# Last mixture of a fused kernel: raw rows of X that carry their norm, logits from centred weights, results scattered straight to the output

**Profile.** The page is one execution under the profiler, slowest core; times in us unless marked ns, Lnnn a source line. Parts: engine busy times, 40 slices in busy tenths (PEclk is TensorE's granted clock), DMA queues, the critical chain, the costliest instruction groups (busy, mean ns, idle before and its releaser), DMA issues. The chain is left out here.

```text
span 1097.7 us, 32356 instructions
## 1 busy us (share of the span) xinstructions
PE 938.4 (85%) x12720; PEld 709.1 (65%) x12720; DVE 754.9 (69%) x1651; ACT 596.6 (54%) x1231; POOL 377.3 (34%) x415
## 2 busy tenths in 40 slices
PE   4689998988889998999976689999978999976993
PEld 2457775455666764677754566679835777755992
DVE  4678786646888857888857676657487888761443
ACT  2656565653556654666646675246654676612561
POOL 5033320425333211333200003846723326064442
PEclk8899999989999999999999799999989999967996
DMA  8499980000000000000020001123310112111225
GB/s 248 134 334 322 290 208 3 1 7 5 2 2 3 3 2 1 2 2 3 3 92 1 1 3 57 45 62 91 99 34 17 35 32 68 50 37 54 71 72 170
DMA packets 82013, 73.12 MB, mean 67 GB/s; under 512 B 7600, under 2 KB 77168, under 8 KB 81872
## 3 DMA queue, kind: packets, MB, share of 16 engines
q1 hardware_dynamic: 76656, 61.49, 20.2%
q0 software_dynamic: 4544, 9.36, 2.5%
q10 hardware_dynamic: 672, 0.27, 0.1%
HBM read 24.42 MB, written 46.46 MB: 65 GB/s over the span
## 5 line engine op out<-in xcount | busy, mean ns | idle before, releaser
L1591 ACT ACTIVATE P_t<-ps_pt 128x512 f32<-128x512 f32 x256 | 146.0, 596 | 137.3 <-PE ps_pt L1914 132.3
L1928 PE MATMUL psT<-VB,P_t 128*64 128x18 f32 x4096 | 165.9, 214 | 26.9 <-ACT P_t L1591 19.9
L1928 PEld LDWEIGHTS psT<-VB,P_t 128*64 128x64 f32 x4096 | 140.4, 137 | 66.0 <-ACT P_t L1591 48.6
L956 DVE TENSOR_REDUCE mx<-ps_sc 128x16 f32<-128x1024 f32 x128 | 150.1, 1215 | 16.7 <-PE ps_sc L1902 16.6
L1914 PE MATMUL ps_pt<-cst,work 128*128 128x128 f32 x1024 | 151.5, 281 | 0.0
L967 DVE TENSOR_TENSOR work<-ps_sc,mx 128x1024 f32<-128x1024 f32 x128 | 150.2, 1215 | 0.0
L1554 ACT ACTIVATE work<-work 128x1024 f32<-128x1024 f32 x128 | 128.2, 1048 | 34.3 <-DVE work L967 34.0
L1914 PEld LDWEIGHTS ps_pt<-cst,work 128*128 128x128 f32 x1024 | 112.2, 142 | 5.5 <-ACT work L1554 1.5
L640 POOL TENSOR_TENSOR kbh<-KT,cst 128x512 f32<-128x512 f32 x64 | 65.2, 1039 | 140.2 <-PE ps_sc L1902 107.0
L640 POOL TENSOR_TENSOR rt<-KT,cst 128x512 f32<-128x512 f32 x64 | 65.5, 1044 | 117.5 <-PE ps_sc L1902 117.4
L763 POOL DMA_INDIRECT ys_dram<-work,to_row x78 | 76.4, 979 | 73.0 <-DVE to_row L1446 38.5
(11 more groups left out here) (333 smaller groups left out, 1658.4 us busy)
## 6 DMA issues: line engine op xcount, KB each, us to landing
xs_dram<-slots SPq DMA_DIRECT2D x1, 17160.0 KB, 57.7
xs_dram<-slots SPq DMA_DIRECT2D x1, 17028.0 KB, 123.0
QT<-ys_dram SPq DMA_DIRECT2D x8, 512.0 KB, 6.1
work<-xs_dram SPq DMA_DIRECT2D x39, 65.0 KB, 1.9
work<-xs_dram SPq DMA_DIRECT2D x39, 64.5 KB, 1.9
VB<-L_ffn_W1b_in SPq DMA_DIRECT2D x8, 258.0 KB, 2.6
ctxT<-ctxT_in SPq DMA_DIRECT2D x4, 512.0 KB, 6.9
X<-x_in SPq DMA_DIRECT2D x4, 512.0 KB, 8.0
```

What stands on the lines that cost most here:

```text
L956: v.tensor_reduce(mx4[:, :, HPR * t:HPR * t + HPR], sc[:, :, HPR * t:HPR * t + HPR], AX.X, ALU.max).then_inc(max_ready, 1)
L1591: act.activation(P_t[:, 512 * c:512 * c + 512], ps_pt[:, 512 * (c % 2):512 * (c % 2) + 512], ACT.Copy).then_inc(p_evac, 1)
L1928: mm = pe.matmul(psT[64 * b:64 * b + 64, 144 * t + 18 * g:144 * t + 18 * g + 18], P_t[:, at:at + 64], VB[:, UNIT * u + 2 * t + b, g, :, :] ...
```

**Old kernel.**

| what | value |
|---|---|
| median of 3 runs | 1104.2 us (1101.93 to 1104.84) |
| profiled execution: time, span | 1099.49 us, 1097.7 us |
| busy: PE, DVE, ACT, POOL | 85%, 69%, 54%, 34% of the span |
| attention 3, first scores to last projection | 829.7 to 966.8 us |
| routing and scatter behind it | to 1003.1 us |
| expert loop | 1003.1 to 1079.2 us |
| results back, add, store | to 1097.7 us |

**Computes.**

```python
x = x + _L3_xcond_ref(_layernorm(x), ctx, ctx, tau, delta, ...)
x = x + _L3_ffn_ref(_layernorm(x), Wr, br, W1, b1, W2, b2)

def _L3_ffn_ref(x, Wr, br, W1, b1, W2, b2):   # 8 experts, 128 -> 512 -> 128
    logits = xf @ Wr.T + br
    expert_idx = jnp.argmax(logits, axis=-1)
    h = relu(einsum('td,efd->etf', xf, W1) + b1[:, None, :])
    y = einsum('etf,edf->etd', h, W2) + b2[:, None, :]
    return y[expert_idx, arange(T)]
```

**Change tried.** The last mixture works on rows of X itself. X gets three more columns for each tile (`x_rows`, 131 columns): the row number, and 1/deviation and -mean/deviation, which `newton` writes there. So nothing has to be normalised before the scatter. The router's weights are centred once, early in the second mixture (one matmul, one DVE operation); the logits of raw rows with centred weights are then scaled by 1/deviation and get the bias (`keep_logits`, two operations where there was one). `normalise_rows` on ACT is gone, and `turn_pair` turns tiles of X and waits for no norm. `PAIR_AT` goes from 5 to 3, so that 15 pairs lie within the attention, and the groups are 12, 8, 4, 4, 4 tiles, of which three are placed in the steps 10, 14 and 16, one in step 17, and only the last four tiles in `last_groups`. POOL scatters twelve tiles (not eight) in the steps 12 to 15 and copies no row numbers.

In the expert loop DVE normalises each loaded tile (`normalise_tile`, one slot ahead) and adds b2 to the raw row (`e_res`), and the result of the second matmul is added to that instead of b2. The scatter goes to the output itself, with a bounds check that drops the rows of padding. The reading back, the last additions and the stores are gone.

```diff
-        X = sb("X", [128, TILES, D])
+        x_rows = sb("x_rows", [128, TILES, D + 3])
+        X = x_rows[:, :, 0:D]
+        row_rstd, row_nmr = x_rows[:, :, D + 1], x_rows[:, :, D + 2]
-        ROW = [D + 2, D + 1]
+        ROW = [D + 2, D + 3]
...
-        GROUP_TILES = [[(8 * q, 8) for q in range(GROUPS)], [(0, 8), (8, 12), (20, 4), (24, 4), (28, 4)]]
+        GROUP_TILES = [[(8 * q, 8) for q in range(GROUPS)], [(0, 12), (12, 8), (20, 4), (24, 4), (28, 4)]]
-        KEEP_AT, BEST_AT, RANK_AT = {8: 0, 14: 1, 16: 2}, {9: 0, 15: 1, 17: 2}, {10: 0, 16: 1}
-        PAIR_AT, PAIRS = 5, 13
+        KEEP_AT, BEST_AT, RANK_AT = {8: 0, 12: 1, 14: 2, 16: 3}, {9: 0, 13: 1, 15: 2, 17: 3}, {10: 0, 14: 1, 16: 2}
+        PAIR_AT, PAIRS = 3, 15
...
 # SP
+                if m == 1:
+                    return
-            for q in range(4):
-                sp.wait_ge(x_updated, TILES * 7 + 8 * q + 8)
-                sp.dma_start(ov[:, 8 * q:8 * q + 8, :], X[:, 8 * q:8 * q + 8, :]).then_inc(stored, 16)
-            sp.wait_ge(stored, 64)
...
 # POOL
-                    if l == 3 and u in (12, 13, 14):
-                        scatter(1, 0, 3 * (u - 12), min(3 * (u - 12) + 3, 8))
+                    if l == 3 and u >= 12:
+                        scatter(1, 0, 3 * (u - 12), 3 * (u - 12) + 3)
-                        pool.tensor_copy(rows_of_x[1][:, ts, D], row_no[:, ts]).then_inc(numbered, 1)
-                        pool.wait_ge(numbered, q + 2)
+                        pool.indirect_dma_start(out_rows, row, y, None, bounds_check=TOK - 1,
+                                                oob_is_err=False).then_inc(rows_out[i], 16)
...
 # DVE
+                v.tensor_tensor(lg, psT[:, at:at + NE * n]..., row_rstd[...]..., ALU.mult).then_inc(logits_kept, 1)
+                v.wait_ge(logits_kept, 2 * q + 1)
+                v.tensor_tensor(lg, lg, rb[...]..., ALU.add).then_inc(logits_kept, 1)
...
-                v.wait_ge(group_norm, 16)
-                for t in range(30, TILES):
-                    v.tensor_scalar(rows_of_x[1][:, t, 0:D], X[:, t, :], rstd[:, t:t + 1], nmr[:, t:t + 1], ...)
-                for q in (3, 4):
-                    keep_logits(q); best_of(1, q); rank_of(1, q, rank_at(q)); place(1, q)
+                keep_logits(4); best_of(1, 4); rank_of(1, 4, rank_at(4)); place(1, 4)
...
+                def normalise_tile(k):
+                    x = rows_at(k)
+                    v.wait_ge(tile_loaded[k % 4], loads(1, k))
+                    wait_reuse(v, e_turned, before + k - 1)
+                    v.tensor_scalar(tile_xn[k % 2], x[:, 0:D], x[:, D + 1:D + 2], x[:, D + 2:D + 3], ALU.mult, ALU.add).then_inc(e_scaled, 1)
...
                         v.tensor_copy(w_tile[s][:, 0:cols], wv[:, bass.ds(expert(j) * cols, cols)]).then_inc(e_weights, 1)
+                    if m == 1 and live(0):
+                        if k + 1 < tiles:
+                            normalise_tile(k + 1)
+                        v.wait_ge(e_scaled, before + k + 1)
+                        x = rows_at(k)[:, 0:D]
+                        v.tensor_tensor(x, x, b2_all[:, bass.ds(expert(j) * D, D)], ALU.add).then_inc(e_res, 1)
...
                         v.tensor_tensor(ys[b // 4 % 2][:, 128 * c:128 * c + 128], psO[b % 2][:, 0:128],
-                                        b2_all[:, bass.ds(expert(c) * D, D)], ALU.add).then_inc(e_y, 1)
+                                        rows_at(b)[:, 0:D], ALU.add).then_inc(e_y, 1)
...
 # ACT
-                def normalise_rows(first, last):
-                    act.wait_ge(group_norm, 2 * (first // 4) + 2)
-                    for t in range(first, last):
-                        act.activation(rows_of_x[1][:, t, 0:D], X[:, t, :], ACT.Identity, ...).then_inc(row_norm, 1)
...
 # PE
                 def turn_pair(p):
-                    pe.wait_ge(row_norm, 2 * p + 2)
-                        mm = pe.transpose(psY[:, 128 * t:128 * t + 128], rows_of_x[1][:, 2 * p + t, 0:D], ident)
+                        mm = pe.transpose(psY[:, 128 * t:128 * t + 128], X[:, 2 * p + t, :], ident)
...
+                    pe.matmul(psP[1][:, 0:NE], ones128[:, :], rw[:, 1, :], start=True, stop=True).then_inc(w_summed, 1)
...
-                            pe.wait_ge(tile_loaded[k % 4], loads(m, k))
+                        x = by_row(xl[k // 4 % 2], 0)[:, j, 0:D] if m == 0 else tile_xn[s]
+                        pe.wait_ge(e_scaled, before + k + 1)
```

More of the change, by code:

```diff
@@ L214, in build @@
         sc2 = [work[1][:, CHUNK * i:CHUNK * i + CHUNK] for i in range(2)]
-        xl = [work[1][:, 2 * CHUNK + TPC * (D + 2) * i:2 * CHUNK + TPC * (D + 2) * (i + 1)] for i in range(2)]
+        xl = [work[1][:, 2 * CHUNK + TPC * (D + 3) * i:2 * CHUNK + TPC * (D + 3) * (i + 1)] for i in range(2)]
         th = [xl[i][:, 0:CHUNK] for i in range(2)]
@@ L267, in build @@
         xs_dram = [nc.dram_tensor(f"xs_dram{m}", [XS_ROWS, ROW[m]], F32).ap() for m in range(2)]
+        out_rows = out.rearrange("b s d -> (b s) d")
         ys_dram = nc.dram_tensor("ys_dram", [SLOTS * 128 + TOK, D], F32).ap()
@@ L973, in values @@
                     v.wait_ge(pv_ready, n + 1)
-                    if l == 3 and u + 1 in KEEP_AT:
-                        keep_logits(KEEP_AT[u + 1])
-                    if l == 3 and u + 1 in RANK_AT:
-                        rank_of(1, RANK_AT[u + 1], rank_at(RANK_AT[u + 1]))
+                    if u < UNITS - 1:
+                        keep_and_rank(u + 1)
                     v.reciprocal(rden[:, :], o[:, :, E]).then_inc(rden_ready, 1)
@@ L983, in values, with keep_and_rank @@
                                     rden[:, :].unsqueeze(2).broadcast_to([128, 2 * H, E]), ALU.mult).then_inc(ots_ready, 1)
+                    if u == UNITS - 1:
+                        keep_and_rank(u + 1)
+                def keep_and_rank(u):
+                    if l == 3 and u in KEEP_AT:
+                        keep_logits(KEEP_AT[u])
+                    if l == 3 and u in RANK_AT:
+                        rank_of(1, RANK_AT[u], rank_at(RANK_AT[u]))
                 def mix_registers(u):
@@ L1034, in attention @@
                         four_variances(7)
-                        rank_of(1, 2, rank_at(2))
-                        place(1, 2)
+                        rank_of(1, 3, rank_at(3))
+                        place(1, 3)
                         four_norms(7)
@@ L1091, in last_groups @@
             def last_groups():
-                v.wait_ge(group_norm, 16)
-                for t in range(30, TILES):
-                    v.tensor_scalar(rows_of_x[1][:, t, 0:D], X[:, t, :], rstd[:, t:t + 1], nmr[:, t:t + 1],
-                                    ALU.mult, ALU.add).then_inc(row_norm_v, 1)
-                for q in (3, 4):
-                    keep_logits(q)
-                    best_of(1, q)
-                    rank_of(1, q, rank_at(q))
-                    place(1, q)
+                keep_logits(4)
+                best_of(1, 4)
+                rank_of(1, 4, rank_at(4))
+                place(1, 4)
             def dispatch():
@@ L1445, in expert_step @@
                         wait_reuse(v, rows_out[i], outs_ahead(m, k))
-                        v.tensor_tensor(to_row[i][:, 0:j + 1], by_row(xl[i], m)[:, 0:j + 1, D], spare_row[:, k - j:k + 1],
-                                        ALU.max).then_inc(row_nos, 1)
+                        numbers = by_row(xl[i], m)[:, 0:j + 1, D]
+                        if m == 0:
+                            v.tensor_tensor(to_row[i][:, 0:j + 1], numbers, spare_row[:, k - j:k + 1], ALU.max).then_inc(row_nos, 1)
+                        else:
+                            v.tensor_scalar(to_row[i][:, 0:j + 1], numbers, float(NOWHERE), None, ALU.add).then_inc(row_nos, 1)
                     if live(0):
```

135 lines of the change are left out of this document (66 added, 69 removed).

**Estimate beforehand.** Limits: PE in the expert loop, POOL behind the attention, a DMA chain at the end. End -15.3, attention -3.3, scatter -17.5, loop +5 make -31.1 us: 1104.2 to 1073, range 1062 to 1085.

**Outcome.** Faster: a run takes 2.6% less time than it did.

The median of the changed kernel is 1076.26 us (four runs, 1067.85 to 1079.45) against 1103.41 for the kernel before (four runs, 1101.93 to 1104.84): a ratio of 0.974, 95% interval 0.969 to 0.980, or 27.1 us less. The profiled execution took 1075.42 us with a span of 1073.5. The forecast was 1073, 1062 to 1085.

The account below looks back on a forecast made before the run.

Parts of the forecast that it names:

- the 0.4 us of leaving the program: Program's end: of 15.7 us behind the last results' landing, some 0.4 us stay, so -15.3 us.
- The step of 7.76 us: Attention 3: a step with a pair falls from 8.20 us by a 0.44 us wait on ACT's normalising.
- The bound of +2.0: Attention 3, worst bound: the removed wait is replaced by another of the same size, +2.0 us against -3.3 forecast.
- rival 2: Expert loop: DVE's normalising of each tile is held up by POOL for long, 23 us in place of 5: 1091; 9%.
- Twelve issues behind the third group's placing: Routing and scatter: only 12 POOL issues of 1.26 us remain behind that placing; the stage gains 17.5 us.
- `slot_row` as next: Before the expert loop: the table of slots could be late next, coming at about 980.8, just before the first load at 982.0.
- the prediction's own list of signs of being wrong: Loop above 2.2 us a slot, POOL DMA above 1.3, first load waiting for `slot_row` or a placing, steps staying at 8.2.
- the circle's dearest part: Expert loop: POOL holds up the weight copy 0.24 us in each two-slot circle, most of the loop's +5 us.
- the old distance: Expert loop: POOL's DMA follows the start of the result's addition by 0.55 us, as before.
- rival 3: Expert loop: the bounds check doubles POOL's DMA, 2.2 us a slot, +12 in place of +5: 1080; 6%.
- rival 4: Expert loop: DVE and POOL take turns wholly, with a doubled DMA; slower than before, +18 us: 1122; 4%.
- Rival 1: Scatter does not start earlier, because group 1 is still placed in step 16; 11 us more: 1084; 7%.

Follow-up runs that it names:

- the second trace: The changed kernel run once more, unchanged: 1081.76 us, ratio 0.978 to the kernel before.
- the three edits together: Changed kernel with first twelve scatters behind key copies, a wide matmul in attention 3's step tails, the residual addition behind the turned tile's copy: 1073.71 us, 0.972 of before.

**Why the prediction was right, and where it was not.**

**The total** came out, in part by luck: the gains lost (attention 9.7 short, end 2.4 short) were partly met by a loop 2.9 cheaper than forecast and 2.1 us of nothing to do with the change, and the range was 23 us wide. The profiled execution gained 24.2 us of span, not 31.1. The range's own sums have two slips. All best bounds together give 1104.2 - 38 = 1066, not 1063; and the worst sum takes the attention at -2 where its worst bound was +2.0, with which it is 1104.2 - 17.5 = 1087, above the range.

**The end: right mechanism, wrong last term.** The reading back is gone, and undoing it costs 12.2. But the 0.4 us of leaving the program was mis-sized: the DRAIN of POOL's queue ends 3.3 us behind its last issue's end (1073.3 - 1069.99), some 2 us beyond the landing. It did so before (4.46 us from 1079.6, by the same row of that trace), beneath the reading back. The cover went, and I did not look what was beneath it. The last DMA also starts 0.80 us behind Y's end (1069.01 - 1068.21) where it was 0.28, as in every slot; with the end undone it is 0.27, so this goes with the check or the new target. Together that is the 2.4 us.

**Attention: step right, stage wrong.** The step of 7.76 us was 7.72. With the scatters behind the key copies the stage is 138.3; less its one drop (step 6 took 9.22, not 7.72) it would be 136.8, 1.4 below before: within my bounds, but short of -3.3. Steps 9 and 13 took 8.3 and 8.2 us, not 7.76, since the choosing of an expert for twelve and for eight tiles on DVE delays the update of X, for which PE then waits (0.56 us in step 9 of the second trace). The rest, 144.5 - 136.8 = 7.7 us, is what I had no term for: drops at the scores and the collision in step 12. The bound of +2.0 ("another wait of the same size") was too narrow, because a wait is not the only thing that can come: the clock can. By steps: 1.6 us each in steps 6 and 8 and 3.1 in step 12 with the collision, all above 7.72, 0.9 in step 13 above 8.2, and behind step 15, where the fifth drop is, 0.75 above the run with the scatters behind.

**The collision** is the mechanism of my rival 2, in another place. The Trainium skill, "SBUF — State Buffer", section "Who interferes with whom", says that a VectorE operation with two SBUF inputs is held up by a GpSimd instruction that reads SBUF. The traces agree, in step 12: two inputs of four columns, 2.69 us beside key copies of 2.05 and an issue of 0.96. In the loop, beside POOL's DMAs, R has two such inputs and took 352 ns at the most: no hold of the length of a DMA is seen there. In the kernel before, the last operations of the same chain ran beside an issue (925.26 to 926.24) at 0.16 each. The change did not move POOL's copies in that step (4.81 and 4.84 us behind the scores); the drop of the clock at step 12's scores moved VectorE's chain by 0.6 us, and that was enough. I weighed the rule only for what the change adds, and not for how little time lay between these two before.

**Routing: right number, one chain of three.** "Twelve issues behind the third group's placing" gave -17.5 against -17.7. The experiment shows that with four issues less nothing moves: the placing of the last group, and through it the slots' rows, end at the same time. I had named `slot_row` as next, 1.2 us earlier than the load; it was level with the last issue, and a first load that waits for it is on the prediction's own list of signs of being wrong. The first slot was then held by PE's clock keepers (to 989.9), with N done at 988.2 and 989.05.

**Loop: step right, price too high.** Y starts 0.80 us behind W (1052.07 - 1051.27), forecast 0.81. But the circle's dearest part, W held 0.24 us in each slot, did not come: W's mean fell from 482 to 436 ns. The forecast let POOL's DMA follow Y at the old distance; it comes 0.5 us later, so that W starts 0.14 us behind a DMA's start in the median slot, not 0.53. Instead N is held, by (392 - 333) ns a slot in the mean, 2.2 us in all, of which most hides: without R and the check, with N, the loop is at 76.5, 0.4 above before. R's place ahead of Y and T costs 1.0, by the three edits together. The other 0.7 goes with R itself or the check; no run parts them. The bounds check costs 67 ns an issue in the mean, 25 in the median of 982 against 957, and, with the new target, the later start; to take it as unchanged was wrong, but POOL's DMA did not double: rival 3 is out, and rival 4 with it. Rival 2 did not come for N, whose mean is 392 ns and not 1.39 or 1.58 us. Rival 1 did not happen: group 1 was placed early enough for its scatter to end at 963.1.

**What to carry to other kernels.**

When a wait or a read-back goes, list what ran beneath it, the queue's drain too: that is the new end. When an instruction takes on a new option, look at when it starts, not only at how long its row is. Where small operations of VectorE pass shortly ahead of GpSimd's copies, look how much time lies between them: 0.6 us of delay was enough to make them meet. And where a stage is PE-bound and its steps change length, keep some microseconds for drops of the clock, and judge such a stage by its own rows over several traces, not by one total.

**What the runs showed of the hardware that I had not expected.**

- A 128x4 DVE operation with two SBUF inputs took 2.69 us, its usual time being 0.15 to 0.2, until a GpSimd copy ended. It had begun 0.60 us ahead of the copy's row; in the second trace of the same kernel the chain's last operation, begun 0.76 ahead (931.38 - 930.62), took 0.16. A DVE maximum over PSUM beside such a copy took its usual 2.33.
- The granted clock fell to its lower level in a stage where PE was busy 15.08 of the 16 us before, with DMA traffic beneath it (129 GB/s) and without (0 GB/s). Six traces had it at the scores of the same four steps; the three others had one, three and one slow scores, mostly at other steps. What sets the place was not settled.
- The DRAIN of POOL's queue at the program's end took 4.46 and 4.47 us in the two kernels, and ended some 2 us beyond the landing of the last indirect DMA.
- An indirect DMA with a bounds check, to the output, started 0.79 us behind the end of the operation that it waited for, in the median slot; one without, to another tensor, 0.28. Its own row was only 25 ns longer.
- An f32 matmul of 18 columns with its own 128x128 weights took 0.25 us (1.51 / 6), six times what I expected from value matmuls of that width.
